# A two-layer perceiver on one core: the projection ahead of a branch, routing batch by batch, and new orders in three attentions

### Which function is being tuned?

```python
x = x + _L0_xattn_ref(_layernorm(x), ctx_1024, ctx_1024, ...)        # A: causal, 16 heads of 8
x = x + _L0_attn_ref(_layernorm(x), Wq, Wk, Wv, Wo)                  # B: causal, rotary
x = x + _L0_ffn_ref(_layernorm(x), Wr, br, W1, b1, W2, b2)           # C: 8 experts
x = x + _L1_xattn_ref(_layernorm(x), ctx_1024, mask, Wq, Wkv, Wproj, bproj)   # D: masked
x = x + _L1_attn_ref(_layernorm(x), ...)                             # E: convolution and scan
x = x + _L1_ffn_ref(_layernorm(x), w_gate, w_up, w_down)             # F: quantised
...
# C, routing, for each batch b of T tokens
probs = softmax(x @ Wr + br, axis=-1)
topk_p, topk_e = top_k(probs, 2)
oh = one_hot(topk_e.reshape(B, T * 2), 8)
pos = (cumsum(oh, axis=1) - oh) at each token's expert
keep = pos < 20                  # int(T / 8 * 1.25)
buf[expert, b, pos] = x where keep
h = relu(buf @ W1 + b1);  y = h @ W2 + b2
out = sum over the two experts of y[expert, b, pos] * (topk_p * keep)
```

### What does the change do?

A: the turn of the first batch's block maxima no longer follows a filler group, and the wait for the value copy moves behind the list products; the second batch's turn comes one group earlier. B: the peak's spread and the rotated queries change places, as do the first division and the second batch's peaks, and ScalarE takes the weight sums ahead of the exponentials. C: each batch has its own logits, top two (from the logits), one-hot, counts and dispatch; the sum of exponentials comes from the activation's accumulator; the keys of D stand where a filler group stood. D: masks are formed during the experts; the first batch's queries and scores precede the second's queries. At the end of D the projection and its filler precede the branch, and the general path makes its own projection. The diff is cut to its core, with eight columns of indentation taken off:

```diff
@@
         e.wait_ge(sem("B_v"), b + 1)
         e.activation(VA[:, b, :, 0:DH], PS[:, 4 * b + 1, P:2 * P].rearrange("p (h d) -> p h d", d=DH),
                      ACT.Copy).then_inc(sem(f"B_va{b}"), 1)
-    exps("B_", 0)
     e.wait_ge(sem("late_in"), 32)
     for m in range(3):
         if m:
             e.wait_ge(sem("wabs"), m)
         e.activation(wjunk[:, :], ffn[:, m * HC * P:(m + 1) * HC * P], ACT.Abs,
                      accum_out=wabs[:, m:m + 1]).then_inc(sem("wabs"), 1)
-    exps("B_", 1)
-    for b in range(B):
-        xn_transposed(2, b)
-    e.wait_ge(sem("C_lg"), 1)
-    e.activation(lg[:, :, :], lg[:, :, :], ACT.Exp).then_inc(sem("C_exp"), 1)
+    for b in range(B):
+        exps("B_", b)
+    xn_transposed(2, 0)
+    e.wait_ge(sem("D_k"), 1)
+    e.activation(KX[:, :, :].rearrange("p s k -> p (s k)"), PS[:, 1, :], ACT.Copy).then_inc(sem("D_kx"), 1)
+    xn_transposed(2, 1)
+    for b in range(B):
+        e.wait_ge(sem("C_buf"), b + 1)
+        e.activation(buf[:, :, b, :], PS[:, 4 * b, 0:E * SLOTS].rearrange("p (e s) -> p e s", e=E),
+                     ACT.Copy).then_inc(sem("C_bufs"), 1)
+        e.wait_ge(sem("C_lg"), b + 1)
+        e.activation(lg[:, b, :], lg[:, b, :], ACT.Exp, accum_out=lsum[:, b:b + 1]).then_inc(sem("C_exp"), 1)
+    e.activation(avec[:, 0:2], part(scanw, SCAN, "ld"), ACT.Exp).then_inc(sem("decay_exp"), 1)
     e.wait_ge(sem("pool_zero"), ZEROED)
     e.wait_ge(sem("D_v"), 1)
     for s in range(B * NS):
-        e.activation(VX[:, s, :, 0:DH], D[:, s * P:(s + 1) * P].rearrange("p (h d) -> p h d", d=DH),
+        e.activation(VX[:, s, :, 0:DH], PS[:, 5, s * P:(s + 1) * P].rearrange("p (h d) -> p h d", d=DH),
                      ACT.Copy).then_inc(sem("D_va"), 1)
-    e.wait_ge(sem("D_k"), 1)
-    e.activation(KX[:, :, :].rearrange("p s k -> p (s k)"), O[:, :], ACT.Copy).then_inc(sem("D_kx"), 1)
-    e.wait_ge(sem("late_in"), 32)
-    e.activation(avec[:, 0:2], part(scanw, SCAN, "ld"), ACT.Exp).then_inc(sem("decay_exp"), 1)
-    for b in range(B):
-        e.wait_ge(sem("C_buf"), b + 1)
-        e.activation(buf[:, :, b, :], T[:, b, 0:E * SLOTS].rearrange("p (e s) -> p e s", e=E),
-                     ACT.Copy).then_inc(sem("C_bufs"), 1)
     e.wait_ge(sem("C_ct"), 1)
     e.activation(combT[:, :, :, :].rearrange("p b h t -> p (b h t)"), D[:, :], ACT.Copy).then_inc(sem("C_cts"), 1)
     for i in range(4):
         e.wait_ge(sem("C_hb"), i + 1)
         t = hid[:, 2 * i:2 * i + 2, :, :]
         e.activation(t, t, ACT.Relu).then_inc(sem("C_h"), 1)
+        if i == 2:
+            e.wait_ge(sem("D_bx"), 1)
+            e.activation(biasX[:, :, :].rearrange("p s k -> p (s k)"), PS[:, 4, :], ACT.Copy)\
+                .then_inc(sem("D_biasx"), 1)
     for b in range(B):
         xn_transposed(3, b)
-    e.wait_ge(sem("D_bx"), 1)
-    e.activation(biasX[:, :, :].rearrange("p s k -> p (s k)"), PS[:, 7, :], ACT.Copy).then_inc(sem("D_biasx"), 1)
     exps_of_D(0, 0)
     hold(0, 0)
     exps_of_D(0, 1)
...
@@
                         PS[:, 4 * b:4 * b + 4, :].rearrange("p t (u r) -> p t u r", r=32),
                         AX.X, ALU.max, apply_transpose=True).then_inc(sem(f"blocks{b}"), 1)
-    def peaks(p, b):
+    def peak_of(p, b):
         e.wait_ge(sem(f"turned{b}"), AT[p] + 1)
         bank = PS[:, 7 if b == 0 else 2, 0:P]
         e.tensor_reduce(peak[:, b, :], bank.rearrange("p (k r) -> p r k", r=32), AX.X, ALU.max)\
             .then_inc(sem(f"peak{b}"), 1)
+    def spread_of(p, b):
         e.wait_ge(sem(f"peak{b}"), AT[p] + 1)
         e.tensor_tensor(spread[:, b, :, :], peak[:, b, :].unsqueeze(1).to_broadcast([P, J * Q4, 32]),
                         part(const, CONST, "spread").unsqueeze(2).to_broadcast([P, J * Q4, 32]),
                         ALU.mult).then_inc(sem(f"spread{b}"), 1)
+    def peaks(p, b):
+        peak_of(p, b)
+        spread_of(p, b)
     def divide(p, b):
         e.wait_ge(sem(f"sums{b}"), AT[p] + 1)
...
@@
     normalise(1, 1)
     block_peaks("B_", 0)
     turn_pairs(1)
-    peaks("B_", 0)
+    peak_of("B_", 0)
     rotated_queries(1)
+    spread_of("B_", 0)
     block_peaks("B_", 1)
+    peaks("B_", 1)
     divide("B_", 0)
-    peaks("B_", 1)
     residual("B_", 0)
     moments(0)
     weight_scales()
@@
     divide("B_", 1)
     residual("B_", 1)
     moments(1)
+    ex = part(const, CONST, "expert")
+    def logits_of(b):
+        return PS[:, 4 * b + 2, 2 * P:2 * P + E]
+    def two_experts(b):
+        e.wait_ge(sem("C_logits"), b + 1)
+        link(e.max(top[:, b, :], logits_of(b)))
+        link(e.max_index(topi[:, b, :], top[:, b, :], logits_of(b)))
+        link(e.tensor_copy(topf[:, b, :], topi[:, b, 0:2]))
+    def one_hot(b):
+        link(e.tensor_scalar(oh1[:, b, :], ex, topf[:, b, 0:1], None, ALU.is_equal))
+        e.scalar_tensor_tensor(ohb[:, b, :], ex, topf[:, b, 1:2], oh1[:, b, :], ALU.is_equal, ALU.add)\
+            .then_inc(sem("C_oh"), 1)
+        e.wait_ge(sem("C_oh"), b + 1)
+        e.tensor_scalar(lg[:, b, :], logits_of(b), top[:, b, 0:1], None, ALU.subtract).then_inc(sem("C_lg"), 1)
+        return step(e.tensor_scalar(far[:, b, :], ohb[:, b, :], 1.0, -2.0 * P, ALU.subtract, ALU.mult))
+    def over_slots(t, b):
+        return t[:, b, :].unsqueeze(2).to_broadcast([P, E, SLOTS])
+    def dispatch(b, ready):
+        e.wait_ge(sem("C_cnt"), b + 1)
+        e.wait_ge(sem("dve_step"), ready)
+        link(e.tensor_tensor(place[:, b, :], PS[:, 4 * b + 3, 0:E], far[:, b, :], ALU.add))
+        e.tensor_tensor(disp[:, b * E:(b + 1) * E, :], over_slots(place, b),
+                        part(const, CONST, "slot").unsqueeze(1).to_broadcast([P, E, SLOTS]), ALU.is_equal)\
+            .then_inc(sem("C_disp"), 1)
+    def combine(b):
+        e.wait_ge(sem("C_exp"), b + 1)
+        link(e.reciprocal(lmax[:, b:b + 1], lsum[:, b:b + 1]))
+        link(e.scalar_tensor_tensor(gates[:, b, :], lg[:, b, :], lmax[:, b:b + 1], ohb[:, b, :], ALU.mult, ALU.mult))
+        e.wait_ge(sem("C_disp"), b + 1)
+        e.tensor_tensor(comb[:, b * E:(b + 1) * E, :], disp[:, b * E:(b + 1) * E, :], over_slots(gates, b), ALU.mult)\
+            .then_inc(sem("C_comb"), 1)
+    two_experts(0)
+    normalise(2, 1)
+    ready = one_hot(0)
+    dispatch(0, ready)
+    two_experts(1)
+    ready = one_hot(1)
+    dispatch(1, ready)
+    combine(0)
+    combine(1)
     kept_any()
...
@@
                 e.tensor_scalar(biasS[0:1, t, :], keepS[:, t, :], 1.0, -NEG, ALU.subtract, ALU.mult)\
                     .then_inc(sem("D_bias"), 1)
-    normalise(2, 1)
-    e.wait_ge(sem("C_logits"), 1)
-    L = S[:, 2, 0:B * E].rearrange("p (b e) -> p b e", b=B)
-    link(e.tensor_reduce(lmax[:, :], L, AX.X, ALU.max))
-    e.tensor_tensor(lg[:, :, :], L, lmax[:, :].unsqueeze(2).to_broadcast([P, B, E]), ALU.subtract)\
-        .then_inc(sem("C_lg"), 1)
-    e.wait_ge(sem("C_exp"), 1)
-    for b in range(B):
-        last = e.max(top[:, b, :], lg[:, b, :])
-    link(last)
-    for b in range(B):
-        last = e.max_index(topi[:, b, :], top[:, b, :], lg[:, b, :])
-    link(last)
...
+        e.tensor_tensor(QB[:, b, :, :], T[:, b, P:2 * P].unsqueeze(1).to_broadcast([P, J, P]),
+                        deltas.unsqueeze(2).to_broadcast([P, J, P]), ALU.mult).then_inc(sem(f"qb{b}"), 1)
+    residual("C_", 0)
+    moments(0)
+    normalise(3, 0)
+    residual("C_", 1)
+    moments(1)
+    queries_of_D(0)
+    normalise(3, 1)
     def general(b):
...
@@
             .then_inc(sem(f"on{b}"), 1)
     e.wait_ge(sem("pool_zero"), ZEROED)
-    queries_of_D(0)
+    block_peaks_of_D(0, 0)
     queries_of_D(1)
-    block_peaks_of_D(0, 0)
     peaks_of_D(0, 0)
     block_peaks_of_D(0, 1)
     peaks_of_D(0, 1)
@@
     e.wait_ge(sem("pv1"), 4)
     divide_of_D(1, PS[:, 4, 0:P], PS[:, 5, 0:P])
     with e.If(e.value_load(most[0:1, 0:1], min_val=0, max_val=NT) > NS):
+        e.wait_ge(sem("D_out"), B)
         for b in range(B):
             general(b)
+        e.wait_ge(sem("D_again"), B)
     both_batches("D_", 4)
@@
         sums(p, b, 0)
         sums(p, b, 1)
         values(p, b, VA, 0)
+        if meanwhile:
+            meanwhile()
         sums(p, b, 2)
         values(p, b, VA, 1)
-        if meanwhile:
-            meanwhile()
         sums(p, b, 3)
         values(p, b, VA, 2)
         values(p, b, VA, 3)
@@
     for b in range(B):
         mm(D[:, b * P:(b + 1) * P], tile(fctx, b), part(first, FIRST, "wv"), stop=False)
         mm(D[:, b * P:(b + 1) * P], ones[0:1, :], part(rows, ROWS, "bv"), start=False).then_inc(sem("A_v"), 1)
-    e.wait_ge(sem("A_va"), 1)
     e.wait_ge(sem("list_pool"), 4)
     mm(PS[0:1, 6, 3 * P:3 * P + B * NT], ones[0:B * NT, 0:1], chosen[:, :])
     mm(PS[:, 6, 3 * P + B * NT:3 * P + B * NT + B], ones[0:B * NT, :], actb[:, :]).then_inc(sem("list_pe"), 1)
-    keep_warm("A_blocks", PS[:, 7, :])
+    e.wait_ge(sem("A_va"), 1)
     e.wait_ge(sem("pool_ones"), 3)
     turn("A_", 0)
     e.wait_ge(sem("qb1"), 1)
@@
     def logits(b):
```

(117 more changed lines are left out.)

### What does the profiler show before the change?

One profiled execution on the slowest core, in us unless ns is written; L12 is line 12 of the kernel. 1 busy time (PEld: TensorE's weight loads), 2 busy tenths in 40 slices (PEclk: granted clock), 3 DMA queues, 4 the chain that ended last, 5 costly groups with the idle time before them and its releaser, 6 DMA issues.

```text
span 143.6 us, 2860 instructions
## 1 busy us (share of the span) xinstructions
PE 110.9 (77%) x1185; PEld 69.3 (48%) x1186; DVE 80.8 (56%) x193; ACT 36.6 (25%) x86; POOL 31.4 (22%) x60
## 2 busy tenths in 40 slices
PE   6788798988969687998969767768945998992022
PEld 2244355643516355997735444635434275751022
DVE  0656766786746649953355674574030542947872
ACT  3321326011905014242020051424500151000210
POOL 8753101111001399996110000000000100010000
PEclk9999999999977978999995999999997799999655
DMA  4989995000000000000000000000000000000001
GB/s 129 363 292 389 430 427 184 5 0 0 5 0 0 2 0 2 5 0 2 5 0 0 5 0 0 5 0 5 0 5 7 0 0 0 0 0 5 0 0 37
DMA packets 3226, 8.27 MB, mean 58 GB/s; under 512 B 357, under 2 KB 1673, under 8 KB 2954
## 3 DMA queue, kind: packets, MB, share of 16 engines
q1 hardware_dynamic: 3066, 7.66, 14.3%
q10 hardware_dynamic: 144, 0.40, 0.9%
HBM read 7.92 MB, written 0.13 MB: 56 GB/s over the span
## 4 chain that ended last, share of the span: by engine, by line
PE 56%; DVE 22%; ACT 8%; issue 7%; POOL 3%; DMA 3%; POOLq 1%; DVEq 0%; another core or an unknown queue 0%; ACTq 0%
PE PS L977 28%; PE PS L1283 6%; PE PS L1033 4%; PE PS L1242 3%; PE PS L1262 3%; DMA X<-in_x 3%; POOL rstd L310 2%; PE PS L1016 2%; ACT PR L399 2%; PE PS L1041 2%; DVE xn L576 2%; PE PS L1206 2%; DVE blocks L831 2%; PE PS L982 2%; PE PS L1052 2%
## 5 line engine op out<-in xcount | busy, mean ns | idle before, releaser
L977 PE MATMUL PS<-onesb 128*128 128x512 bf16 x76 | 21.6, 424 | 1.3 <-POOL onesb L294 1.3
L305 POOL TENSOR_TENSOR rstd<-veps,neghalf 128x2 f32<-128x2 f32 x2 | 1.4, 698 | 54.0 <-DVE veps L596 54.0
L977 PEld LDWEIGHTS PS<-onesb 128*128 128x128 bf16 x76 | 7.7, 108 | 11.2 <-issue 5.3
L831 DVE TRANSPOSE_TENSOR_REDUCE blocks<-PS 128x64 f32<-128x2048 f32 x4 | 9.3, 2317 | 4.6 <-PE PS L1242 4.6
L399 ACT ACTIVATE PR<-PS 128x512 f32<-128x512 f32 x16 | 8.3, 602 | 14.1 <-PE PS L1262 14.1
L310 POOL TENSOR_TENSOR rstd<-veps,neghalf 128x1 f32<-128x1 f32 x8 | 4.4, 557 | 32.5 <-DVE veps L571 32.5
L392 ACT ACTIVATE PR<-PS 128x512 f32<-128x512 f32 x16 | 8.3, 602 | 12.8 <-PE PS L1033 12.8
L545 DVE TRANSPOSE_TENSOR_REDUCE blocks<-PS 128x64 f32<-128x2048 f32 x4 | 9.3, 2315 | 3.4 <-PE PS L1016 3.4
L409 ACT ACTIVATE xnT<-PS 128x128 f32<-128x128 f32 x10 | 2.8, 278 | 28.9 <-PE PS L982 28.9
L1041 PE MATMUL PS<-PR,oneV 128*32 128x128 f32 x128 | 6.8, 298 | 0.9 <-ACT PR L392 0.7
L576 DVE TENSOR_SCALAR xn<-X,mv,rstd 128x128 f32<-128x128 f32 x12 | 4.4, 382 | 5.4 <-POOL rstd L310 3.5
(11 more groups left out here) (226 smaller groups left out, 214.4 us busy)
## 6 DMA issues: line engine op xcount, KB each, us to landing
w<-in_w SPq DMA_DIRECT2D x4, 512.0 KB, 8.0
w<-in_w SPq DMA_DIRECT2D x2, 1024.0 KB, 11.7
scanw<-in_scanw SPq DMA_DIRECT2D x1, 906.0 KB, 13.6
ffn<-in_ffn SPq DMA_DIRECT2D x1, 768.0 KB, 15.0
const<-in_const ACTq DMA_DIRECT2D x1, 387.5 KB, 3.4
selfw<-in_selfw SPq DMA_DIRECT2D x1, 384.0 KB, 3.7
first<-in_first SPq DMA_DIRECT2D x1, 321.0 KB, 4.0
cross<-in_cross SPq DMA_DIRECT2D x1, 256.0 KB, 3.9
```

The source lines that it names most:

```text
L831: link(e.tensor_reduce(blocks[:, f, :, 0:J * Q4], PS[:, 4 * f:4 * f + 4, :].rearrange("p t (u r) -> p t u r", r=32), AX.X, ALU.max, apply_ ...
L977: return e.matmul(out, lhsT, rhs, start=start, stop=stop, skip_group_check=True)
```

### What were the times without the change?

| what | us |
|---|---|
| median of 3 runs (lowest, highest) | 147.33 (145.69, 150.41) |
| the profiled execution, its own time | 145.74 |
| span of its trace | 143.6 |
| TensorE busy | 110.9 |
| VectorE busy | 80.8 |
| ScalarE busy | 36.6 |
| GpSimd busy | 31.4 |

### What was predicted before the run?

It took a chain through TensorE and VectorE as the bound; 1.6 + 0.4 + 0.1 - 1.0 + 0.1 gave 1.2 us less than 147.33 us, 146.1 us, stated as 145.8 us, range 142.6 to 148.2 us.

### Did it help?

The kernel now needs 6.7% more time.

The changed kernel takes 157.5 us (median of 4 runs, 156.2 to 161.61), the kernel before 148.87 us on the same chip (4 runs, 145.69 to 151.9). The ratio is 1.0667, with a 95% interval from 1.0409 to 1.0924: slower. The profiled execution took 156.2 us, its span is 154.0 us against 143.6 us, and the mean granted clock of TensorE is 0.846 against 0.918. Executions of one kernel lie several microseconds apart here: medians, here and in the experiments, are over all of them, ratios over those within 1.5% of the kernel's fastest, and stretches are compared by trace.

The account below looks back on a forecast made before the run.

Parts of the forecast that it names:

- the term of the routing: Routing by batch, stage C: shorter chains on VectorE, but the last gate ready about when it was; 0.1 us gained.
- The cross attention: Stage D: block maxima start about 1.7 us earlier, but masks and 1.94 us of filler follow the second queries; 1.0 us lost.
- The branch: End of D: hiding the projection and putting filler ahead gains 0.9 us, 0.8 us given back; net 0.1 us.
- given back at the scan: Before the scan's projections: TensorE's idle time moves there, so they start at the lower clock; 0.8 us lost.
- strongest way to the other side: VectorE's branch hides wholly, about 2 of 3.73 us come off, cross attention loses under 0.5 us: 143.2 us; over 2% faster 0.34.
- The first two attentions: A: earlier turns of the block maxima, 1.6 us gained; B: reciprocal behind the second batch's peaks, 0.4 us gained.

### Why was the prediction wrong?

The forecast was 145.8 us, with a range up to 148.2 us; the kernel took 157.5 us.

**The main cause.** The experts of stage C ran at the lower level of TensorE's clock: their first 64 matmuls took 14.0 us instead of 7.3 us, and the stretch from them to the experts' second products grew by 7.14 us of the 10.40 us that the span lost. The clock was low there because routing batch by batch leaves TensorE waiting for VectorE and ScalarE just ahead of the experts: 1.15 us before the matmul that gathers the second batch's tokens, and 1.58 us before the transposes of the gates, which before the change followed without a pause. In the traced execution the clock fell at about 48.5 us, in the wait ahead of the second logits, where the change had taken out a filler group, and stayed at 0.50. With that filler alone put back, behind the projection of D's keys, the fall only moved to 58 us, into a wait of 1.91 us ahead of the transposes, and the kernel took 157.27 us. With 16 filler matmuls more in the routing's waits and all else equal, it took 146.91 us, ratio 0.9979 (0.9924 to 1.0034), and the experts began at a clock of 1.00: without the pauses the change has no loss. The other way round, six small copies on VectorE that hold the transposes back in the kernel before made it take 157.54 us, ratio 1.0681 (1.0567 to 1.0795), and the experts took 13.55 us; there the loss is shown, but not which of its pauses let the clock fall, since it fell at about 61 us, before the copies' own pause.

**The step that failed** was the term of the routing. The prediction followed VectorE's and ScalarE's chain, found that the last gate would be ready about when it was, and put down a gain of 0.1 us; the routing lost 2.11 us up to the experts, and the experts 7.14 us. On that chain alone it missed by 0.6 us: with the pauses filled, the routing from the transpose ahead of the second logits to the experts took 8.12 us against 7.60 us. But it asked only when the experts start, and not at what clock. The profile before already showed the dip to 0.50 at 52 to 54 us and the recovery to 1.00 just before the experts. The prediction read the idle time of TensorE as free, where it set the rate of the next 7 us of work.

Two simpler stories fall. The removed filler alone is not the cause: without it the kernel before took 146.85 us, ratio 1.0014, and put back into the changed kernel by itself it left 157.27 us. The earlier place of the projection of D's keys alone is not either: with the projection put back behind the second logits, the changed kernel took 158.24 us.

The Trainium skill, "TensorE: Matmul & The Clock Gate", section "HAM oscillation — how this bites in real kernels", tells of a kernel in which waits for DMA between groups of matmuls throw TensorE back to the lower clock, so that each group starts cold. The traces agree that waits do it, here waits for VectorE: in the changed kernel with only the filler behind the key projection put back, the clock was 1.00 up to 58 us, with TensorE busy for 0.87 of the last 4 us, and 0.50 through the experts.

**The cross attention.** The prediction saw that masks and filler would come behind the second queries and counted a net loss of 1.0 us. The direction was right and the size wrong: an earlier start of the scores by 0.70 us, then 2.91 us more up to the first peak. The gain that it named held: from the combination, the block maxima begin 1.57 us earlier, where it said 1.7 us. The loss behind them, 2.7 us by its sum, was 3.78 us. It priced the filler at its old 1.94 us; after 2.22 us of idle time it ran at the lower clock and took 2.74 us. With the filler alone moved ahead of the wait, the stretch from first scores to first peak fell from 8.02 to 5.19 us and the kernel took 153.46 us.

**The branch.** The prediction gave 0.9 us of gain and 0.8 us given back at the scan. The gain was larger: 2.26 us up to the transposes, since VectorE passes its branch and adds within 1.15 us of its last division, where TensorE had stood 3.73 us. The return was 1.37 us, because the scan's first matmuls started at the lower clock after TensorE's 2.60 us of idle time, as the prediction had said. That price is not paid in every execution: in the changed kernel with D's filler matmuls moved ahead of a wait, the same 20 matmuls of E came after 2.17 us of idle time and took 4.57 us instead of 6.02 us. Half of the strongest way to the other side that it named, a short branch on VectorE, did come true; it was no match for the experts.

**The first two attentions.** Forecast 2.0 us (1.6 in A, 0.4 in B), measured 1.26 us up to the second logits. Behind its normalisation A gained 1.28 us, and B gained 0.72 us; the normalisation itself, which took 0.77 us longer, moved A back by 0.74 us. The last is luck and not the change: of two kernels traced later, the changed one with its filler put back took 0.77 us for it, and the kernel before with copies added 1.55 us.

Had the experts kept their clock, the sum would have come out near nothing, and not at the forecast 1.2 us less: with the pauses filled the span is 143.8 us against 143.6 us.

### What carries over to other kernels?

Before splitting or moving a routing or any chain of small steps, read the granted clock at the start of the next long run of matmuls and through it, and what TensorE does in the few microseconds ahead of it: pauses that looked free there doubled the run that followed, 14.0 us instead of 7.3 us. If an edit opens such pauses, put independent matmuls or filler into them, and check the clock in the windows rather than the busy share, since TensorE was as busy at the lower clock as at the upper. When filler stands behind a wait, its price is what it takes at the clock which that wait leaves: 2.74 us here, where it took 1.94 us before.

### What did the runs show of the hardware?

The Trainium skill, "TensorE: Matmul & The Clock Gate", section "What's actually happening", says that "the default state is throttled, and activity releases the throttle." The experts do not bear that out if activity is read as the profile's busy time: TensorE was busy for 4.00 of 4.00 us at 70 to 74 us of the changed kernel, as in every window since 58.7 us, and the granted clock stayed 0.50. Nor did the experts keep a clock that was up: in the changed kernel with D's filler matmuls moved, they began at 59.12 us at 1.00, behind a wait of 1.90 us, and the clock fell at about 59.3 us with TensorE busy throughout. What raises the clock was not settled: in the changed kernel with the key projection put back, nearly 6 us of logits and projections at 0.50 did not bring it up, ahead of two pauses of 0.97 and 1.75 us, while in the kernel before without its filler a similar run did, ahead of pauses of 0.82 and 0.78 us.

A branch that is not taken costs engines unequal times: TensorE stood 3.73 us at it in the kernel before and at most 2.60 us in the changed one; VectorE passed it within the 1.15 us between its last division and its next addition.
